# A new order behind the loop: four tiles of gate products first, residuals by VectorE, silu by ScalarE

### What is the reference?

```python
# recurrent part, 16 steps of two layers, then
x = gelu(lstm_out @ proj_w.T + proj_b) + input_seq
h = h + layernorm(x) * ln_g + ln_b
# feed-forward part
def fp4_linear(x, w):
    return einsum('bsk,nk->bsn', fp4_quant_dequant(x), fp4_quant_dequant(w))
gate = fp4_linear(h, w_gate)        # 256 -> 704
y = fp4_linear(h, w_up)             # 256 -> 704
h = h + fp4_linear(silu(gate) * y, w_down)   # 704 -> 256
```

### What was edited?

Behind the loop TensorE does the gate products of tiles 0 to 3 before the first transposes, and those of tiles 4 to 6 behind the transposes of tiles 0 to 2; tile 7's come behind tile 3's down products. VectorE reads the down products from their bank and adds the residual; ScalarE's copy and GpSimd's addition are gone. From tile 1 on ScalarE gives silu of the gate, so VectorE multiplies once instead of twice; tile 0 keeps tanh. In the loop, the rows are turned behind layer 1's products, with the copies (ScalarE) and the low parts (GpSimd) later to match. The order of the other work is set anew on all four engines.

```diff
@@ POOL
-            def residual(j):
-                pool.wait_ge(down_copied, j + 1)
-                pool.tensor_tensor(res[:, j % 2, 0:D], res[:, j % 2, 0:D], h[:, j], ALU.add).then_inc(res_ready, 1)
...
-                if t >= 6 and t % 2 == 0:
-                    low_xq(t // 2 - 3)
...
+                if t >= 6 and t % 2 == 0:
+                    low_xq(t // 2 - 3)
@@ ACT
-            def tanh_gate(j):
+            def gate_of(j):
...
-                e.activation(ff_tanh, gu[j % 2][:, 0:INNER], ACT.Tanh, scale=0.5).then_inc(tanh_ready, 1)
+                if j == 0:
+                    ins = e.activation(ff_act, gu[j % 2][:, 0:INNER], ACT.Tanh, scale=0.5)
+                else:
+                    ins = e.activation(ff_act, gu[j % 2][:, 0:INNER], ACT.Silu)
+                ins.then_inc(gate_ready, 1)
...
-            def keep_down(j):
-                e.wait_ge(down_ready, j + 1)
-                if j >= 2:
-                    e.wait_ge(out_done[j % 2], 16 * (j // 2))
-                e.activation(res[:, j % 2, 0:D], ps[:, 7, D:2 * D], ACT.Identity).then_inc(down_copied, 1)
...
             for t in range(T):
                 if t >= 2:
                     keep_state1(t - 2)
-                if t >= 6 and t % 2 == 0:
-                    keep_xq(t // 2 - 3)
                 lstm_act(0, t + 1)
...
                     lstm_tanh(1, t)
+                if t >= 6 and t % 2 == 0:
+                    keep_xq(t // 2 - 3)
@@ DVE
-            def inner_scales(j):
+            def inner_product(j):
...
+                else:
+                    e.tensor_tensor(x, ff_act, gu[j % 2][:, INNER:2 * INNER], ALU.mult).then_inc(gu_used, 1)
...
+            def residual(j):
+                e.wait_ge(down_ready, j + 1)
+                if j >= 2:
+                    e.wait_ge(out_done[j % 2], 16 * (j // 2))
+                e.tensor_tensor(res[:, j % 2, 0:D], ps[:, 7, D:2 * D], h[:, j], ALU.add).then_inc(res_ready, 1)
...
+            lstm_pre(1, T)
+            lstm_cell(1, T)
             skip_stats(6)
             gained(6)
-            lstm_pre(1, T)
-            lstm_cell(1, T)
             final_rows(6)
+            inner_product(0)
             inner_scales(0)
+            inner_round(0)
+            inner_product(1)
             last_scale(6)
...
+            residual(4)
+            inner_round(6)
+            inner_scales(7)
+            residual(5)
+            inner_round(7)
+            residual(6)
+            residual(7)
@@ PE
             def turn_hq(j):
...
-                    e.wait_ge(down_copied, j)
...
+                    if ic == 4 and j:
+                        e.wait_ge(res_ready, j)
...
+                if t:
+                    layer1(t - 1)
                 if t >= 6 and t % 2 == 0:
                     turn_xq(t // 2 - 3)
-                if t:
-                    layer1(t - 1)
...
             layer1(T - 1)
+            gate_up(0)
             turn_xq(5)
-            gate_up(0)
             turn_state1(T - 1)
             projection(7)
             gate_up(1)
             gate_up(2)
+            gate_up(3)
             for j in range(TILES):
                 turn_hq(j)
-                if j + 3 < TILES:
-                    gate_up(j + 3)
+                if j in (0, 1, 2):
+                    gate_up(j + 4)
                 down(j)
-                if j == 1:
+                if j == 0:
                     turn_xq(6)
+                if j == 2:
+                    turn_xq(7)
                 if j == 3:
-                    turn_xq(7)
+                    gate_up(7)
```

More of the change, by code:

```diff
@@ L133, in program @@
         ff = arena[:, 0:3520].rearrange("p (a i) -> p a i", a=5)
-        ff_steps, ff_tanh = ff[:, 3], ff[:, 4]
+        ff_steps, ff_act = ff[:, 3], ff[:, 4]
         ff_scale = arena[:, 3520:3520 + 3 * 2 * INNER // BLK]
@@ L228, in program @@
         skip_added = sem("skip_added")
-        tanh_ready = sem("tanh_ready")
+        gate_ready = sem("gate_ready")
         xq_diff = sem("xq_diff")
@@ L233, in program @@
         hq_diff = sem("hq_diff")
-        down_copied = sem("down_copied")
         wq_ready = sem("wq_ready")
@@ L562, in _ @@
                     skip((t - 3) // 2)
-            inverse_root(6, 1)
-            low_xq(5)
+                if t >= 6 and t % 2 == 0:
+                    low_xq(t // 2 - 3)
             inverse_root(6, 1)
             inner_unit(0)
+            inverse_root(6, 1)
+            inner_scaled(0)
+            low_xq(5)
             skip(7)
-            inner_scaled(0)
-            rows_scaled(6)
             inner_unit(1)
             inverse_root(7, 1)
+            inverse_root(7, 1)
+            rows_scaled(6)
             inner_scaled(1)
-            inverse_root(7, 1)
-            residual(0)
             inner_unit(2)
-            residual(1)
             low_xq(6)
             inner_scaled(2)
+            inner_unit(3)
             rows_scaled(7)
-            inner_unit(3)
-            residual(2)
+            inner_scaled(3)
             inner_unit(4)
-            inner_scaled(3)
-            residual(3)
             low_xq(7)
[L586 to L590, removed]
+            inner_scaled(4)
+            inner_unit(5)
+            inner_unit(6)
+            inner_scaled(5)
+            inner_scaled(6)
+            inner_unit(7)
+            inner_scaled(7)
         @block.scalar
@@ L802, in _ @@
             lstm_act(1, T)
+            lstm_tanh(1, T)
+            gate_of(0)
             keep_xq(5)
-            lstm_tanh(1, T)
             keep_state1(T - 1)
-            tanh_gate(0)
             gelu(7)
+            gate_of(1)
+            gate_of(2)
             last_norm(6)
-            tanh_gate(1)
             keep_hqt(0)
-            tanh_gate(2)
-            keep_down(0)
+            gate_of(3)
+            gate_of(4)
+            keep_xq(6)
+            keep_hqt(1)
             last_norm(7)
[L814 to L818, removed]
-                if j == 1:
-                    keep_xq(6)
-                if j == 3:
-                    keep_xq(7)
+            keep_hqt(2)
+            gate_of(5)
+            keep_xq(7)
+            gate_of(6)
+            keep_hqt(3)
+            keep_hqt(4)
+            gate_of(7)
+            keep_hqt(5)
+            keep_hqt(6)
+            keep_hqt(7)
         @block.vector
@@ L1183, in rows_round, with inner_scales @@
                 e.wait_ge(xq_diff, j + 1)
-            def inner_scales(j):
+            def inner_product(j):
                 x = ff[:, j % 3]
-                e.wait_ge(tanh_ready, j + 1)
+                e.wait_ge(gate_ready, j + 1)
                 if j >= 3:
                     e.wait_ge(hqt_turned, j - 2)
-                link(e.scalar_tensor_tensor(x, ff_tanh, 1.0, gu[j % 2][:, 0:INNER], ALU.add, ALU.mult))
-                e.tensor_tensor(x, x, gu[j % 2][:, INNER:2 * INNER], ALU.mult).then_inc(gu_used, 1)
+                if j == 0:
+                    link(e.scalar_tensor_tensor(x, ff_act, 1.0, gu[0][:, 0:INNER], ALU.add, ALU.mult))
+                    e.tensor_tensor(x, x, gu[0][:, INNER:2 * INNER], ALU.mult).then_inc(gu_used, 1)
+                else:
+                    e.tensor_tensor(x, ff_act, gu[j % 2][:, INNER:2 * INNER], ALU.mult).then_inc(gu_used, 1)
                 e.wait_ge(gu_used, j + 1)
+            def inner_scales(j):
+                gain = 2.0 if j == 0 else 1.0
                 scale, inv = ff_scales(j)
-                link(e.tensor_reduce(scale, x.rearrange("p (b k) -> p b k", k=BLK), AX_X, ALU.max,
+                link(e.tensor_reduce(scale, ff[:, j % 3].rearrange("p (b k) -> p b k", k=BLK), AX_X, ALU.max,
                                      apply_absolute_value=True))
-                link(e.tensor_scalar(scale, scale, 1.0 / 12.0, 1e-12, ALU.mult, ALU.max))
+                link(e.tensor_scalar(scale, scale, 1.0 / (6.0 * gain), 1e-12, ALU.mult, ALU.max))
                 link(e.reciprocal(inv, scale))
-                e.tensor_scalar(inv, inv, STICKY / 2, None, ALU.mult).then_inc(hq_inv, 1)
+                e.tensor_scalar(inv, inv, STICKY / gain, None, ALU.mult).then_inc(hq_inv, 1)
+            def residual(j):
[3 more added lines that the diff above has]
+                e.tensor_tensor(res[:, j % 2, 0:D], ps[:, 7, D:2 * D], h[:, j], ALU.add).then_inc(res_ready, 1)
             def inner_round(j):
@@ L1225, in _ @@
                     rows_round((t - 5) // 2)
+            lstm_pre(1, T)
+            lstm_cell(1, T)
             skip_stats(6)
             gained(6)
-            lstm_pre(1, T)
-            lstm_cell(1, T)
             final_rows(6)
+            inner_product(0)
             inner_scales(0)
+            inner_round(0)
+            inner_product(1)
             last_scale(6)
+            inner_scales(1)
+            inner_product(2)
+            skip_stats(7)
             rows_unit(6)
[L1234 to L1237, removed]
             gained(7)
@@ L1240, in _ @@
             final_rows(7)
+            rows_round(6)
```

(26 more changed lines are left out.)

### Where does the old version spend its time?

How to read it: one execution, slowest core, us unless ns; L and a number is a source line. 1 busy time by engine, 2 the same in 40 slices (tenths; PEclk the granted TensorE clock), 3 DMA queues, 4 the chain that set the end, 5 groups by cost and what they waited for, 6 DMA issues and landing times.

```text
span 569.7 us, 5675 instructions
## 1 busy us (share of the span) xinstructions
PE 480.0 (84%) x1936; PEld 309.1 (54%) x1936; DVE 417.2 (73%) x751; ACT 171.0 (30%) x361; POOL 234.8 (41%) x234
## 2 busy tenths in 40 slices
PE   5899999998697989879768998889698878776665
PEld 4778888887343567667622333323232457555433
DVE  3489998898588969967737687787777689944440
ACT  0123433133122124510023454554455531211101
POOL 1445555463315425860446445444522234322221
PEclk9999999999988978958989998998799988777666
DMA  8999998502910000100000000000000000000000
GB/s 330 423 422 422 421 370 310 213 21 67 445 83 0 2 0 0 38 0 2 0 0 0 2 1 2 0 2 0 1 1 2 0 0 10 10 10 9 9 9 18
DMA packets 8139, 52.08 MB, mean 91 GB/s; under 512 B 936, under 2 KB 1968, under 8 KB 2992
## 3 DMA queue, kind: packets, MB, share of 16 engines
q1 hardware_dynamic: 8112, 51.74, 22.7%
HBM read 50.69 MB, written 1.05 MB: 91 GB/s over the span
## 4 chain that ended last, share of the span: by engine, by line
PE 45%; DVE 32%; POOL 6%; ACT 5%; issue 5%; DMA 5%; SPq 1%; POOLq 0%; DVEq 0%; ACTq 0%
PE ps L1298 15%; PE ps L1445 10%; PE ps L1262 9%; DMA arena<-in_x 5%; PE ps L1526 4%; PE ps L1361 3%; DVE arena L994 2%; POOL arena L504 2%; DVE bst L838 2%; DVE cst L1134 2%; DVE h L1055 2%; DVE pooled L1130 1%; DVE attw L1125 1%; DVE xn L868 1%; POOL arena L428 1%
## 5 line engine op out<-in xcount | busy, mean ns | idle before, releaser
L1298 PE MATMUL ps<-arena 128*128 128x256 f32 x512 | 114.0, 384 | 9.4 <-DMA arena<-in_x 9.4
L1298 PEld LDWEIGHTS ps<-arena 128*128 128x128 f32 x512 | 98.1, 192 | 24.4 <-DMA arena<-in_x 11.0
L398 POOL TENSOR_TENSOR arena<-arena,pooled 128x2048 f32<-128x2048 f32 x16 | 59.0, 3685 | 64.6 <-DVE pooled L925 64.6
L1445 PE MATMUL ps<-arena,h0T 128*64 128x512 f32 x248 | 64.4, 645 | 0.0
L625 ACT ACTIVATE arena<-arena 128x2048 f32<-128x2048 f32 x16 | 30.6, 1911 | 89.1 <-POOL arena L398 89.1
L920 DVE TENSOR_REDUCE pooled<-arena 128x128 f32<-128x2048 f32 x16 | 36.4, 2277 | 19.2 <-DMA arena<-in_xg 19.2
L1361 PE MATMUL ps<-high,x_high_low 128*128 128x512 f32 x128 | 41.4, 441 | 2.3 <-DVE h L1055 2.3
L1526 PE MATMUL ps<-gu_parts,xq_parts 128*128 128x512 f32 (+1 forms) x144 | 39.4, 437 | 2.9 <-DVE arena L1192 2.9
L923 DVE TENSOR_REDUCE pooled<-arena 128x128 f32<-128x2048 f32 x16 | 36.4, 2276 | 4.2 <-PE ps L1262 4.2
L932 DVE TENSOR_REDUCE pooled<-arena 128x128 f32<-128x2048 f32 x16 | 36.4, 2277 | 1.4 <-ACT arena L625 1.4
L1526 PEld LDWEIGHTS ps<-gu_parts,xq_parts 128*128 128x128 f32 x144 | 31.6, 227 | 10.0 <-issue 4.0
(11 more groups left out here) (178 smaller groups left out, 849.0 us busy)
## 6 DMA issues: line engine op xcount, KB each, us to landing
arena<-in_xg SPq DMA_DIRECT2D x16, 1024.0 KB, 15.5
arena<-in_x SPq DMA_DIRECT2D x15, 1024.0 KB, 13.6
arena<-in_lstm_w SPq DMA_DIRECT2D x1, 4096.0 KB, 23.0
arena<-in_convw SPq DMA_DIRECT2D x3, 1024.0 KB, 17.1
arena<-in_experts SPq DMA_DIRECT2D x1, 2048.0 KB, 9.5
arena<-in_w_gu SPq DMA_DIRECT2D x1, 1408.0 KB, 11.7
params<-in_params SPq DMA_DIRECT2D x1, 1038.0 KB, 26.3
arena<-in_convw SPq DMA_DIRECT2D x2, 512.0 KB, 6.1
```

The lines of the kernel that those rows point to most:

```text
L398: pool.tensor_tensor(xg[n % XG], xg[n % XG], bc(mean[:, c % 2, cc * CR + r0:cc * CR + r0 + P].unsqueeze(2), [P, P, BS]), ALU.subtract).the ...
L1298: ins = e.matmul(ps[:, 2 * (c % 2) + o, 0:CR], convw[:, k, cc, o * P:(o + 1) * P], xin[:, k // 4, k % 4, cc], start=(k == 0 and cc == 0), ...
L1445: ins = e.matmul(ps[u * SEQ:(u + 1) * SEQ, bank], src[:, cc], lstm_w[:, w, cc, u], start=(start and cc == 0), stop=(stop and cc == DC - 1))
```

### How long did it take before?

| | before |
|---|---|
| median of 3 runs | 571.92 us |
| profiled execution | 571.57 us, span 569.7 us |
| PE busy | 480.0 us (84%) |
| DVE busy | 417.2 us (73%) |
| ACT busy | 171.0 us (30%) |
| POOL busy | 234.8 us (41%) |

### Faster or slower?

Faster: a run takes 7.4% less time than it did.

The changed kernel takes 528.87 us (528.73 to 529.15), against 571.77 us before in the same comparison: a ratio of 0.9256, 95% interval 0.9234 to 0.9279. That is 42.9 us less; 25 us were forecast, and the time lies under the range of 533 to 560 us.

A forecast was written before the change was run, and what follows sets the result against it. The prediction took the end behind the loop to be set, tile by tile, by a round trip between in-order engines. From 571.9 us it took 17 us behind the loop and 8 us in it: 547 us, range 533 to 560 us.

The forecast's parts named there:

- the term behind the loop: Behind the loop: most of TensorE's 25.0 us of waits for GpSimd's block multiplies would go, 17 us net.
- One round trip: Behind the loop, per tile: down products, ScalarE's copy (0.39 us), GpSimd's residual (0.72 us), block multiplies (2.70 us), next transposes.
- VectorE's 24.1 us of waiting for the gate's activation: Behind the loop: VectorE's 24.1 us of waiting, beside TensorE's 25.0 us, read as neither engine being full.
- About even: VectorE behind the loop: a residual added per tile against one 886 ns product spared on seven tiles, about even.
- The loop: In the loop: about 12.6 us of TensorE's waits for rows GpSimd scales, over five steps; 8 us net gain.
- VectorE's own queue: In the loop: VectorE's in-order chain takes back part of the gain from the wait, leaving 8 us net.
- The strongest contrary case: VectorE's in-order residuals wait for down products and delay later tiles, clock stays low: 576 us; chance of slower 0.04.

### Why was the prediction right in direction and too small?

The main cause of the 42.9 us is that the new order breaks several round trips between in-order queues behind the loop at once. Behind the loop 38.0 of the 42.7 us between the two profiled spans were won, and of these 21.8 us are waits that TensorE no longer has (31.9 to 10.1 us) and 15.6 us are the same products in less time (83.6 to 68.0 us), at a granted clock of 0.96 in place of 0.75.

**The step that failed is the size of the term behind the loop: 17 us were forecast, 38.0 us came.** The prediction took TensorE's 25.0 us of waits before the transposes as all there was to win, kept 17 us of them net, and left every product at its old length. The waits gave 21.8 us. The other 15.6 us were missing from the sum, although the page before had TensorE's clock at 0.50, its lower level of 1.2 GHz, in a stretch with down products of the last tiles. The last three tiles' took 5.6 to 5.8 us before, behind waits of 2.6 to 4.6 us ahead of the transposes and 1.0 us behind them; after the change most took 3.05 us, and TensorE's longest wait in the whole stretch was 1.3 us. Gate products went from up to 6.0 us to mostly 4.1 us. That the waits caused this was shown by keeping TensorE busy in them with products that go nowhere, GpSimd's chain standing as before: the granted clock behind the loop rose to 0.94, the products that count took 68.2 us in place of 83.6, and the last tile's down products 3.05 us. The Trainium skill says the same for waits on DMA ("TensorE: Matmul & The Clock Gate", the section on HAM oscillation): a wait that lets the clock gate fall makes the products behind it start at half rate, each time anew. The trace before agrees, with 5.71 us for the last tile's down products behind waits of 2.62 and 1.00 us. But that filled kernel gained only 0.8% of the time (566.0 us), for the trips still stood between the tiles: the 15.6 us count in full only because the trips are gone as well.

**One round trip was named, and there were more.** The prediction put the wait on the residual in GpSimd's queue and took VectorE's 24.1 us of waiting for the gate's activation only as a sign that VectorE was not full. That wait was the mark of a second trip: ScalarE's queue had the activation of tile j+2 behind the copies of tile j, and VectorE's rounding of tile j+1 behind that activation. With the residual moved alone the kernel took 562.0 us, 0.987 of before, at some 12 us per tile; with the activation moved alone 570.1 us, 0.995; with both 555.9 us, 0.971, and VectorE's wait for the activation was down to 2.3 us. Two trips run side by side, and the longer one sets the pace, so the parts are worth more together (2.9 hundredths) than alone (1.3 and 0.5). From the other end, giving the residual back to ScalarE and GpSimd in the new order cost 3.7 hundredths, about 21 us (548.6 us): it is the largest of the parts that were undone singly, and only worth that much once the other trips are gone.

**"About even" for VectorE was too low.** The forecast set the added residuals against the spared products and dropped both. The eight residuals take 0.42 us each on VectorE and the seven spared products 0.89 us, and VectorE's busy time behind the loop fell from 68.3 to 64.0 us. Where the trips are gone VectorE sets the pace: in the changed kernel it is busy 46.2 of the 50 us from 456 to 506 us. With tanh and two products per tile in the new order the kernel took 535.7 us, 6.8 us more than the change, for 6.2 us of VectorE's work; but its executions lie between 532.6 and 537.9 us, and in the profiled one TensorE's products were 5.0 us longer at a lower clock, so how much of it is VectorE's work alone is not shown. Four tiles ahead are worth about as much, for with three the kernel took 536.2 us.

**The loop was right, a little too large.** Forecast were 8 us of the about 12.6 us that TensorE waited for the scaled rows. The traces give 5.9 us, and putting the loop back as it was gave 535.3 us, 6.4 us more than the change. VectorE's own queue took back much of the rest, as the prediction said it would: TensorE's waits in the loop for VectorE's rows of the recurrent state rose from 6.6 to 12.4 us.

**What stays open.** The kernel before with residual and gate activation moved and the rows of tiles 6 and 7 turned earlier took 0.965 of the time before (552.5 us); the changed kernel with the loop put back took 0.939 (535.3 us). Silu (0.9 hundredths) and the fourth tile ahead (1.0) account for 1.9 of the 2.6 hundredths between, if they add. The last 0.7, some 4 us, was not isolated. No run tried by themselves the new orders of VectorE's and GpSimd's queues, or TensorE's later wait for the bank of the down products, ahead of the fifth transpose of a tile in place of the first.

The strongest contrary case, VectorE's residuals holding up later tiles at 576 us, did not come about with the new order: VectorE waits 8.2 us for down products behind the loop, 4.6 us of that for the very last tile. Its mechanism is real, though. With the residual and the activation moved in VectorE's old order, VectorE waited 19.8 us for down products, 7.6 us of that for the last tile, and one of the other waits, 4.2 us, lay in the chain that ended last, ahead of tile 7's product and tile 6's rounding.

### What carries over to other kernels?

Where one engine waits for a round trip through in-order queues, look for every trip of nearly the same length before pricing one: the wait of an engine that seems idle, for an operation that stands behind something unrelated in its queue, is such a trip. Undoing one part in the finished version and making one part alone in the old version give different prices (21 us and 8 us here), and the difference is what the other trips still hid. Where TensorE waits between tiles and the granted clock is low in the same rows, price the products at the length that they have in rows at the higher level, not only the waits, but only if the waits go: with the waits merely filled, 15.4 us of shorter products brought some 5 us here.

### What did the runs show of the hardware?

A short VectorE operation can take as long as a GpSimd operation that runs beside it. In the changed kernel's loop, the same operation of 128 elements per partition takes 0.22 us at one place and 3.18 us at another, where GpSimd's subtraction of 1,408 elements started 0.11 us ahead of it:

```profile
400.46 3.21 POOL L507 TENSOR_TENSOR gu_parts<-arena,gu_parts 128x1408 fp32r<-128x1408 f32 x1
400.57 3.18 DVE L1132 TENSOR_SCALAR pooled<-attw 128x128 f32<-128x128 f32 x1
...
422.40 0.22 DVE L1132 TENSOR_SCALAR pooled<-attw 128x128 f32<-128x128 f32 x1
```

The VectorE operation ends 0.08 us behind GpSimd's. The Trainium skill ("SBUF — State Buffer", the section on the two separate sides) tells of a port pair that VectorE and GpSimd share as an exclusive lock: where a VectorE operation needs it, in a two-port mode or with two inputs in SBUF beside a GpSimd operation that reads SBUF, the later of the two stands still for the whole of the other's instruction. These rows agree with that, though they don't show the mode of the operation. Both kernels have two such operations in the loop: before, this one (3.19 us beside GpSimd's 3.22 us) and one of a single element per partition (2.96 beside 3.19 us); after, this one and a product (3.28 beside 3.31 us). So the traces show no part of the gain in it; which VectorE operation is stretched changed with the order of the queues.
